# Layer norm inside the feed-forward loop of a two-block transformer: row scaling moved to ScalarE, root chain to GpSimd, the turn one tile later

**Profile.** The page is one execution under the profiler, slowest core; times in us unless marked ns, Lnnn a source line. Parts: engine busy times, 40 slices in busy tenths (PEclk is TensorE's granted clock), DMA queues, the critical chain, the costliest instruction groups (busy, mean ns, idle before and its releaser), DMA issues. The chain is left out here.

```text
span 1587.1 us, 27484 instructions
## 1 busy us (share of the span) xinstructions
PE 1344.7 (85%) x9558; PEld 605.4 (38%) x9558; DVE 1286.8 (81%) x2288; ACT 988.5 (62%) x1292; POOL 317.5 (20%) x574
## 2 busy tenths in 40 slices
PE   4786999999999999999999967899557766779987
PEld 2453223222222323223223213666423334358754
DVE  5896899989989899898989904877678999575668
ACT  3542455878878787887878875565246564247642
POOL 2210100201102011110201112332000067400455
PEclk9886788999999999999999998999868888799999
DMA  6886402320424214142230026567454145666767
GB/s 205 270 266 173 68 8 44 48 73 5 75 43 78 43 20 83 21 78 44 40 81 5 8 46 185 163 195 224 142 164 134 50 140 184 207 209 201 246 190 235
DMA packets 158280, 186.21 MB, mean 117 GB/s; under 512 B 18116, under 2 KB 134212, under 8 KB 157124
## 3 DMA queue, kind: packets, MB, share of 16 engines
q1 hardware_dynamic: 152008, 167.77, 38.7%
q0 software_dynamic: 6144, 16.79, 3.2%
HBM read 100.88 MB, written 83.36 MB: 116 GB/s over the span
## 5 line engine op out<-in xcount | busy, mean ns | idle before, releaser
L1244 DVE TENSOR_REDUCE att_m_part<-att_mx 128x1 f32<-128x512 f32 (+3 forms) x1152 | 680.9, 652 | 60.3 <-PE att_mx L1310 31.5
L1272 ACT ACTIVATE att_prob<-att_score,late_score_scale 128x1024 f32<-128x1024 f32 (+3 forms) x640 | 593.1, 985 | 188.5 <-PE att_score L1349 184.8
L1310 PE MATMUL att_mx<-early_kop,early_qop 48*128 48x512 f16 (+3 forms) x1280 | 355.0, 377 | 36.2 <-DVE att_m_part L1244 20.9
L1332 PE MATMUL att_pv<-att_prob,early_v 128*32 128x512 f32 (+3 forms) x2560 | 312.9, 562 | 2.0 <-POOL att_prob L1211 1.9
L1349 PE MATMUL att_score<-early_qop,early_kop 50*128 50x512 f16 (+3 forms) x1280 | 267.6, 368 | 8.3 <-ACT att_prob L1272 7.4
L1211 POOL TENSOR_SCALAR_AFFINE_SELECT att_prob<-att_prob 128x256 f32<-128x256 f32 x256 | 102.7, 407 | 697.8 <-ACT att_prob L1272 696.9
L1310 PEld LDWEIGHTS att_mx<-early_kop,early_qop 48*128 48x128 f16 x1280 | 97.3, 94 | 376.1 <-DVE att_m_part L1244 331.1
L2088 PE MATMUL rwkv_prod<-rwkv_xm,late_mixT 128*128 128x512 f32 x192 | 100.9, 681 | 27.9 <-ACT rwkv_kvr L2051 19.2
L1349 PEld LDWEIGHTS att_score<-early_qop,early_kop 50*128 50x128 f16 x1280 | 76.2, 95 | 76.1 <-ACT att_prob L1272 60.4
L2310 POOL DMA_INDIRECT moe_yg<-results,routing_slot_i x64 | 64.4, 1006 | 134.4 <-DMA results<-moe_y 115.5
L1860 POOL DMA_INDIRECT rows<-rwkv_xs,routing_slot_i x64 | 65.1, 1017 | 130.4 <-DVE routing_slot_i L1951 100.6
(11 more groups left out here) (254 smaller groups left out, 1770.9 us busy)
## 6 DMA issues: line engine op xcount, KB each, us to landing
moe_xt<-rows SPq DMA_DIRECT2D x46, 256.0 KB, 2.9
results<-moe_y SPq DMA_DIRECT2D x46, 256.0 KB, 2.3
qk<-qkv_parts SPq DMA_DIRECT2D x32, 256.0 KB, 3.9
va<-qkv_v SPq DMA_DIRECT2D x8, 1024.0 KB, 6.7
early_v<-va SPq DMA_DIRECT2D x8, 1024.0 KB, 7.8
routing_xp<-parts SPq DMA_DIRECT2D x32, 256.0 KB, 3.4
rows<-att_zeros SPq DMA_DIRECT2D x8, 864.0 KB, 6.2
early_kop<-qk SPq DMA_DIRECT2D x48, 128.0 KB, 4.6
```

The costliest lines, as they stand in the source:

```text
L1244: nc.vector.tensor_reduce(cells[:, sides[0]:sides[-1] + 1, some], mx[:, banks[0]:banks[-1] + 1, 0:len(hps) * w].rearrange("p a (h w) -> p ...
L1272: nc.scalar.activation(prob[:, r % (PROBS * HP), :, n0:], score[:, r % 2, :, n0:], ACT.Exp, scale=late_weights.score_scale[:, 0:1])\
L1310: op = nc.tensor.matmul(bank[:, n * w:(n + 1) * w], qop[rows, slot, t, hp, i * P:(i + 1) * P], kop[rows, slot, hp, c * GT:c * GT + w], sta ...
L1332: op = nc.tensor.matmul(pv[at, n0:], v[:, slot, j, at], prob[:, (st * HP + h // 2) % (PROBS * HP), h % 2, n0:], start=(j == 0), stop=(j == ...
```

**Timings so far.**

| | before |
|---|---|
| time, median of 3 runs | 1594.83 us (1592.57 to 1595.57) |
| profiled execution | 1588.91 us, span 1587.1 us |
| TensorE busy over the span | 1344.7 us (85%) |
| VectorE busy | 1286.8 us (81%) |
| ScalarE busy | 988.5 us (62%) |
| GpSimd busy | 317.5 us (20%) |
| gelu of the feed-forward stage | 64 of them, from 961.0 to 1119.7 us |
| 1040 to 1060 us: TensorE, VectorE, ScalarE, GpSimd | 18.01, 15.98, 11.82, 5.99 us busy; granted clock 1.00 |
| 1060 to 1080 us, the same | 17.79, 14.37, 10.07, 5.99 us busy; granted clock 0.91 |

**Task.**

```python
def _layernorm(x, axis=-1, eps=1e-05):
    m = jnp.mean(x, axis=axis, keepdims=True)
    v = jnp.var(x, axis=axis, keepdims=True)
    return (x - m) / jnp.sqrt(v + eps)

# _L0_ffn_ref: x (2, 2048, 256), w1 (1024, 256), w2 (256, 1024)
        bw1 = _binarize(w1)
        h = jnp.einsum('bsd,hd->bsh', x, bw1) + b1
        h = jax.nn.gelu(h, approximate=False)
        bw2 = _binarize(w2)
        out = jnp.einsum('bsh,dh->bsd', h, bw2) + b2
...
    x = L0_attn_x
    xn = _layernorm(x, axis=-1)
    x = x + _L0_attn_ref(xn, L0_attn_w_qkv, L0_attn_w_out) + _L0_ffn_ref(xn, L0_ffn_w1, L0_ffn_b1, L0_ffn_w2, L0_ffn_b2)
    xn = _layernorm(x, axis=-1)
    x = x + _L1_attn_ref(xn, ...) + _L1_ffn_ref(xn, ...)
    return x
```

**Modification.** The stage's layer norm takes the form that the first stage of the kernel already uses. VectorE takes only the moments and the integer guess; GpSimd runs the Newton rounds and makes the shift, ahead of its own work for the new group; ScalarE scales the rows as x*r + shift, between chunks 3 and 4 of its step; TensorE turns the rows before tile 3, after chunk 7, and not before tile 2. VectorE then makes its eight low parts without a break.

```diff
--- before.py
+++ after.py
@@ -1409,7 +1409,7 @@
         out_ps = s.ps("out_ps", [P, TG, C])
         att_ps = s.ps("att_ps", [P, TG, C])
         turned = s.ps("turned", [P, KC, GT])
-        ln = LayerNorm(s, turned, full=True)
+        ln = LayerNorm(s, turned, full=True, scalar=True)
 
         den_in, rden_done, rden_out = s.sem("den_in"), s.sem("rden_done"), s.sem("rden_out")
         ident_in = s.sem("ident_in")
@@ -1541,14 +1541,22 @@
                     op = nc.gpsimd.tensor_tensor(xb[:, slot, j], xin[:, slot, j], b2[:, :], ALU.add)
                 op.then_inc(xb_done.sem, 1)
 
-            in_groups(pool, each)
+            ln.read.open(pool)
+
+            def step(at):
+                new, _, old = at
+                if old:
+                    ln.root(nc, pool, old[0], old[1])
+                if new:
+                    each(*new)
+
+            rolling(pool, step, 3)
 
         @block.vector
         def _(dve):
             x1_done.open(dve)
             sum_done.open(dve)
             low_done.open(dve)
-            ln.xn_done.open(dve)
             ln.lo_done.open(dve)
             dve.wait_ge(ident_in, 16)
             hid_scale.vector(nc, dve, out_ps[0:1, 0, 0:P], out_ps[:, 0, P:P + 1], ident)
@@ -1592,14 +1600,9 @@
                     ln.low(nc, dve, g, slot)
                 if old:
                     dve.wait_ge(x1_done.sem, x1_done.done(old[0]))
-                    ln.statistics(nc, dve, old[0], x1[:, old[1]])
+                    ln.moments(nc, dve, old[0], old[1], x1[:, old[1]])
                 if new:
-                    low(*new, range(0, 2))
-                if old:
-                    dve.wait_ge(rows_out[old[1]], old[2] * 16 + 16)
-                    ln.normalise(nc, dve, old[0], old[1], x1[:, old[1]])
-                if new:
-                    low(*new, range(2, FC))
+                    low(*new, range(FC))
 
             rolling(dve, step, 4)
             expert_weights.maxima(nc, dve)
@@ -1608,11 +1611,18 @@
         def _(act):
             gelu_done.open(act)
             ln.hi_done.open(act)
+            ln.xn_done.open(act)
             act.wait_ge(hid_scale.found, hid_scale.ready)
 
-            def hidden(g, slot, use):
+            def rows(g, slot, use):
+                act.wait_ge(rows_out[slot], use * 16 + 16)
+                ln.scaled(nc, act, g, slot, x1[:, slot])
+
+            def hidden(g, slot, use, old):
                 act.wait_ge(out_done.sem, out_done.freed(g, 2))
                 for m in range(FC):
+                    if m == FC // 2 and old:
+                        rows(*old)
                     c = g * FC + m
                     act.wait_ge(hid_done.sem, hid_done.done(c))
                     act.wait_ge(low_done.sem, low_done.freed(c, GELUS))
@@ -1630,9 +1640,11 @@
             def step(at):
                 new, _, old = at
                 if new:
-                    hidden(*new)
+                    hidden(*new, old)
                 if old:
                     g, slot, use = old
+                    if not new:
+                        rows(*old)
                     act.wait_ge(xn_out[slot], use * 48 + 48)
                     ln.high(nc, act, g, slot)
 
@@ -1686,7 +1698,7 @@
                 for chunks, tile in (((0, 1, 2), 0), ((3, 4), 1), ((5, 6), 2), ((7,), 3)):
                     if new:
                         hidden(*new, chunks)
-                    if old and tile == 2:
+                    if old and tile == 3:
                         ln.turn(nc, pe, old[0], old[1], ident[:, :])
                     if mid:
                         output(*mid, tile)
```

**Estimate beforehand.** A ring of waits, not TensorE's or VectorE's work, was taken to set the 20.8 us step. Six steps +17 us, draining steps about +1 and +4, sum +22, less a little for overlapping handovers: 1616 us, range 1606 to 1628.

**After the run.** Slower: a run takes 1.9% more time than it did.

The changed kernel takes 1622.26 us (median of 8 runs, 1618.85 to 1624.03) against 1591.65 us for the kernel before, measured beside it (8 runs). The ratio is 1.0189, 95% interval 1.0174 to 1.0204: 30.6 us slower. The profiled execution has a span of 1619.6 us, against 1587.1 before.

A forecast was written before the change was run, and what follows sets the result against it.

The forecast's parts named there:

- Freeing VectorE gains nothing: Feed-forward loop: the change takes work off VectorE that is not on the ring of waits setting the step.
- about 4 us a step: Feed-forward loop: the VectorE time that the change was said to free in each step.
- The wait at chunk 6: TensorE, ready at 1048.1, waits some 4.6 us for chunk 4's PSUM buffer, held until ScalarE's gelu at about 1052.7.
- the chain: GpSimd's 15 dependent operations of about 0.2 us, with gaps of 0.08 to 0.19 us: about 4.9 us.
- A step of 23.3 to 23.8 us: Feed-forward step from tile 0 to next tile 0 after the change: 2.5 to 3.0 us longer than 20.8.
- the rest behind the wait: Chunk 6 (0.9 us) plus what lay between turn and next tile 0 (10.0 us), taken over unchanged.
- 17 were forecast: Six steps with both a new group and an old one: +17 us together.
- The draining steps: Two last steps run moments, GpSimd chain and ScalarE scaling in a row: about +1 and +4 us.
- The way to the other side: Chain and scaling over before TensorE reaches chunk 6: about 1581 us; faster by over 0.2% given 0.04.
- 2.4 us in six steps: In the branch to the other side, TensorE's idle time per step that would vanish in six steps.

**Why the prediction was right in direction and range, and short by 6 us.**

The forecast was 1616 us, range 1606 to 1628, slower with a chance of 0.93. Measured were 1622.26 us against 1591.65 us: +30.6 us where about +22 was forecast. The forecast started from 1594.83 us for the kernel before, 3 us more than was then measured beside the change; that hid a part of the miss, by luck.

**The main cause.** ScalarE works in program order, and the change puts a wait between its gelu of chunk 3 and of chunk 4: it must scale the rows there, and for that wait for the root chain, GpSimd's fifteen small operations on the row statistics. The first product has two PSUM buffers, so chunk 6 can't start before gelu of chunk 4. ScalarE stood 5.55 us in a step, and TensorE 5.43 us. Moving only the scaling two chunks later, with all work on the same engines and the turn (the transposes of the scaled rows) as late, gave 1589.32 us: 32.9 us less. So it is the place of the wait that makes the kernel slower than before, not ScalarE's 2.1 us of added work, nor the work moved to GpSimd. The step adds up: with the turn alone moved later, and chain and scaling left on VectorE, it took 18.5 us; the wait of 5.4 us and the 2.3 us of slow clock behind it (below) make 26.2 of the 26.4 us measured.

**Freeing VectorE gains nothing: held.** Its group of low parts waited 93.9 us for ScalarE after the change and 44.0 before; the time taken off it became idle time. With the chain put back on VectorE the kernel did not get slower (1619.26 us). The "about 4 us a step" is a little high: chain and scaling stood from 1047.63 to 1050.99 in the kernel before, 3.4 us, and the guess stayed on VectorE.

**The wait at chunk 6, forecast 4.6 us: 5.4.** The mis-sized term is the chain: forecast 4.9 us, measured 5.7 (1053.16 to 1058.84). Fifteen operations at the first stage's length was the assumption. In this stage the first three took 0.55 to 0.58 us and all later ones about 0.20, and the slow ones are those beside VectorE's low parts (1052.88 to 1054.96). In the first draining step, with no low part beside it, the first three took 0.20 to 0.22 us and the chain 4.6 us (1158.58 to 1163.19). The Trainium skill, GPSIMD Engine Reference, "Key points", says that GpSimd shares its SBUF interfaces with VectorE and meets contention where VectorE reads two SBUF inputs; the low part does read two, and the trace agrees (0.55 against 0.20 us).

**A step of 23.3 to 23.8 us: 26.4.** The step that failed is the rest behind the wait, chunk 6 and all up to the next tile 0, which the sum took over at the speed that it had before, 10.9 us. It took 13.4 us (1061.66 to 1075.05). The wait of 5.4 us brought a stretch at half clock (0.50, then 0.64 of full speed) that was in no term. With 22 discarded matmuls inside the wait the clock stayed at 1.00, that rest took 10.7 us (1059.71 to 1070.39), the steps fell from 26.4 to 24.1 us and the kernel took 1612.6 us. So 2.3 us a step are clock and the rest is waiting. The table has the stage in the profiled executions, cut at the last high cast that still belongs to a full step (high cast: ScalarE makes the fp16 high part of the turned rows, once a step):

| | six steps, start-up included | tail | stage |
|---|---|---|---|
| before | 162.9 | 43.8 | 206.7 |
| changed | 193.7 | 49.0 | 242.7 |
| changed, with the discarded matmuls | 181.2 | 48.4 | 229.6 |

With the discarded matmuls the six steps cost 18.4 us more than before (181.2 - 162.9, rounded), where 17 were forecast; the slow clock adds the other 12.5. But the kernel before had slow-clock stretches itself: two of its five intervals were 22.5 and not 20.8 us long. The forecast started from 20.8 us for every step; on that footing the difference is about 22 us and not 18.4 (an estimate: 18.4 and twice 1.7 us), the longer chain included. The Trainium skill, TensorE: Matmul & The Clock Gate, Part 1, describes TensorE as half clocked by default and released by activity. That fits these rows: 1.2 GHz after 5.4 us of idleness, 2.4 GHz when the idle time is filled.

**The draining steps, about +1 and +4 us: the sum held, the account did not.** The tail grew by 5.1 us (49.0 - 43.8, rounded). From high cast to high cast the first draining step grew by 4.8 us (13.07 to 17.83) and the second by 0.4 (19.56 to 19.95). And the 5.1 us are what is left of two larger amounts: with the turn alone moved later the tail took 39.9 us, 3.9 less than before, so chain and scaling one after the other on two engines cost 9.0 us from there. That the two nearly made the forecast sum is luck.

**The way to the other side, 1581 us, needed chain and scaling done before TensorE comes to chunk 6.** The scaling ended at 1060.94, 4.7 us after TensorE was ready (1056.23). What that branch put on the removed idle time, "2.4 us in six steps", was too small as well: with the turn alone moved later the wait before it and the half-clock stretches behind it both went, and the kernel took 1571.11 us, 21.1 us less than the kernel before on the same chip (1592.2). Moved rows, moved chain and late turn were judged as one; the last was a gain by itself, and the first two lose against it even at the better place: with the scaling two chunks later the turn waits 2.02 us in each step, and the kernel takes 18.2 us more than with the late turn alone.

**What stays open.** The stage is 36.0 us longer in the profiled pair, the spans 32.5, and the medians differ by 30.6: the rest of an execution differs by a few us from one profile to the next, for reasons that no run here shows. In the profiled execution before, some steps met the slow clock and others not; how many do in the timed ones isn't recorded. Either may be why the kernel with the scaling two chunks later, whose profiled span is 2.2 us longer than before, was 0.2% shorter when timed. That is argued, not shown.

**What to carry to other kernels.**

When work moves to an engine with idle time, don't ask how much idle time it has but where in its program order the new wait stands, and which buffer the next instruction behind it would have released: here 2.1 us of work on an engine that was 59% busy in that window (11.82 of 20 us) cost 5 us a step against the kernel before (26.4 against 21.5), and two chunks further on the kernel was as fast as before. When a wait on TensorE grows, add to it what the following matmuls lose at half clock, 2.3 us behind a 5.4 us wait here. Test the parts of a change singly: the late turn alone made the kernel 1.4% faster, and with moved chain and scaling, even at the better place, that gain was gone.

**What the runs showed of the hardware that was not expected.**

- A wait of about 2.0 us ahead of the turn was followed by slow matmuls in some steps of the kernel before and not in others (16 matmuls in 3.09 us at 1074.21, in 1.91 us at 1052.84). The two waits with slow matmuls behind them were 2.01 us long, the four others of the full steps 1.82 to 1.94 us. The length alone doesn't decide it: with the scaling two chunks later, waits of 2.02 us in every step were followed by none: its five intervals are 20.86 us each.
- Operations on 128x4 values are slowed by larger operations of the other engine, in both directions. GpSimd's took 0.55 us beside VectorE's low parts and 0.20 us without; VectorE's took 0.64 to 0.65 us beside GpSimd's 128x256 additions and 0.16 to 0.17 us later in the same chain. With the chain moved to VectorE it took 4.2 us and not the 3.0 expected, and the kernel changed by 3.0 us (1622.26 to 1619.26) and not by 15 to 22.
